# A DLRM tower on one core: the product's shared factor staged in PSUM, the opening reordered, the lookups spread

### What is the reference?

```python
e = stack([tbl_f[ids[:, f]] for f in range(39)], axis=1)      # 1024 x 39 x 16, float32
x = e
for W in (W0, W1):                                             # 128 outputs each
    inter = (x[:, :, None, :] * e[:, None, :, :]).reshape(B, last * 39, 16)
    x = einsum('bid,hi->bhd', inter, W)
    outs.append(x.sum(axis=-1))
h = concatenate([outs[0], outs[1], dense_ctx], axis=1)         # 272
h = maximum(h @ W_top1 + b_top1, 0)                            # 512
h = maximum(h @ W_top2 + b_top2, 0)                            # 256
y = h @ W_top3
```

### What was edited?

- ScalarE copies the factor that a product of `multiply` shares (copy 0, 2, then 3 of the items) to one PSUM bank, and VectorE reads it there; the other factor is read from SBUF as before. The three products of a chunk are of 2, 2 and 3 blocks, as before.
- ScalarE issues DMAs of unit 0 alone; SyncE issues all 21 of every other unit. Chunks from 24 on are also loaded two at a time.
- The opening is reordered: `dense` is loaded and multiplied first; W1 and the MLP's weights are loaded after the first units; the ids of the lookups go to the SBUF that W1 takes later.
- The lookups: two groups of four fields ahead of chunk 0, then one group in each of ten chunks, in columns of two gram banks that are free (their own bank goes to the staging). Tile 1's last two groups were ahead of chunk 0 before.
- `sum_squares` moves from after the first pair to beside `spread`; in the first four chunks `diagonal` comes ahead of `multiply`. Stores are counted on two semaphores, and some are issued a unit earlier.

```diff
-UNITS = [(c,) for c in range(8)] + [(c, c + 1) for c in range(8, 24, 2)] + [(c,) for c in range(24, ALL)]
+UNITS = [(c,) for c in range(8)] + [(c, c + 1) for c in range(8, ALL, 2)]
 UNIT_OF = {c: u for u, cs in enumerate(UNITS) for c in cs}
-SHARED = (0, 4, 5, 6, 7, len(UNITS) - 1)
+AHEAD = 5
+LEAD = 4
...
-        hot_ps = pb("hot_ps")
+        stage_ps = pb("stage_ps")
...
+        hot_cols = GROUP * PARTS * WIDTH
         gram_cols = BLOCKS * J * SB
+        hot_ps = [gram_ps[2 + n][:, gram_cols:gram_cols + hot_cols] for n in range(2)]
...
+            for dst, src in ((dense_sb[:], dense), (wtd_sb[:], wtd), (b1_sb[:], b1)):
+                sp.dma_start(dst, src).then_inc(dense_loaded, 16)
             for n, (lo, hi) in enumerate(BATCHES):
                 sp.dma_start(small_tab[:, first_slot[lo]:first_slot[hi], :],
                              small[:, first_slot[lo]:first_slot[hi], :]).then_inc(small_loaded[n], 16)
                 if n == 0:
-                    sp.dma_start(ids_rep, ids_small.to_broadcast([P, len(HOT_TILES), SMALL * P])).then_inc(ids_rep_loaded, 16)
-            for dst, src in ((dense_sb[:], dense), (wtd_sb[:], wtd), (b1_sb[:], b1)):
-                sp.dma_start(dst, src).then_inc(dense_loaded, 16)
+                    sp.dma_start(ids_rep[0], ids_small[:, 0, :].to_broadcast([P, SMALL * P])).then_inc(ids_rep_loaded[0], 16)
             for dst, src in ((w0[:], w0a), (w0_other[:], w0b), (ws[:], w0_squares)):
                 sp.dma_start(dst, src).then_inc(w0_loaded, 16)
-            sp.dma_start(w1_sb[:], w1).then_inc(w1_loaded, 16)
-            for dst, src in ((wt1_sb[:], wt1), (wt2_sb[:], wt2), (b2_sb[:], b2), (wt3_sb[:], wt3)):
-                sp.dma_start(dst, src).then_inc(mlp_loaded, 16)
             for u, unit in enumerate(UNITS):
-                store(u)
+                if u <= AHEAD:
+                    store(u)
+                if u >= AHEAD and u + 1 < len(UNITS) and UNITS[u][0] < CHUNKS * 2:
+                    store(u + 1)
+                elif u > AHEAD and UNITS[u][0] > CHUNKS * 2:
+                    store(u)
                 if unit[0] % CHUNKS == 0 and unit[0] // CHUNKS in HOT_TILES:
                     store_small(HOT_TILES.index(unit[0] // CHUNKS))
-                load(u, RUNS[0:SHARED_RUNS] if u in SHARED else RUNS)
+                load(u, RUNS[0:SHARED_RUNS] if u == 0 else RUNS)
+                if u == 0:
+                    for h in range(1, len(HOT_TILES)):
+                        sp.dma_start(ids_rep[h], ids_small[:, h, :].to_broadcast([P, SMALL * P])).then_inc(ids_rep_loaded[h], 16)
+                if u == 1:
+                    sp.wait_ge(ids_small_ready, len(HOT_TILES))
+                if u in (1, 2):
+                    part = slice((u - 1) * FIELDS // 2, u * FIELDS // 2)
+                    sp.dma_start(w1_sb[:, part, :], w1[:, part, :]).then_inc(w1_loaded, 16)
+                if u == 3:
+                    for dst, src in ((wt1_sb[:], wt1), (wt2_sb[:], wt2), (b2_sb[:], b2), (wt3_sb[:], wt3)):
+                        sp.dma_start(dst, src).then_inc(mlp_loaded, 16)
...
-            def share_load(u):
-                c = UNITS[u][-1]
-                act.wait_ge(stored, stores_before[u])
-                if c // CHUNKS in HOT_TILES:
-                    act.wait_ge(small_stored, 16 * CHUNKS * (HOT_TILES.index(c // CHUNKS) + 1))
-                if u == 0:
-                    act.wait_ge(items_cleared, 1)
-                if c >= SLOTS:
-                    act.wait_ge(pairs_done, 3 * (c - SLOTS + 1))
-                    act.wait_ge(spread_done, c - SLOTS + 1)
-                load_runs(act, UNITS[u], RUNS[SHARED_RUNS:])
+            def share_load():
+                act.wait_ge(*stores_before[0])
+                act.wait_ge(items_cleared, 1)
+                load_runs(act, UNITS[0], RUNS[SHARED_RUNS:])
+
+            def stage(c, n):
+                act.wait_ge(*loads_before[c])
+                if c >= 1 or n >= 1:
+                    act.wait_ge(pairs_done, 3 * c + n)
+                nc.scalar.copy(stage_ps[:], items[:, c % SLOTS, STAGED[n], :]).then_inc(staged, 1)
...
-            small_part(0, 0)
-            act.wait_ge(ids_rep_loaded, 16)
-            copy_ids(0)
-            small_part(0, 1)
-            small_part(1, 0)
-            small_part(1, 1)
-            small_part(2, 0)
-            small_part(2, 1)
-            for h in range(1, len(HOT_TILES)):
-                copy_ids(h)
             act.wait_ge(dense_loaded, 48)
             for n in range(2 * M1):
                 copy_dense(n)
-            share_load(0)
+            small_part(0, 0)
+            copy_ids(0)
+            for n in range(len(BATCHES)):
+                small_part(n, 1)
+                if n + 1 < len(BATCHES):
+                    small_part(n + 1, 0)
+            share_load()
+            for n in range(3):
+                stage(0, n)
+            for h in range(1, len(HOT_TILES)):
+                copy_ids(h)
             for c in range(ALL):
                 k, s = divmod(c, CHUNKS)
-                if c >= 2:
+                if c < LEAD:
+                    if c >= 2:
+                        for r in range(BANKS):
+                            copy_gram(c - 2, r)
+                    copy_x1(c)
+                    for n in range(3):
+                        stage(c + 1, n)
+                    continue
+                if c + 1 < ALL:
+                    stage(c + 1, 0)
+                copy_gram(c - 2, 0)
+                copy_gram(c - 2, 1)
+                if c + 1 < ALL:
+                    stage(c + 1, 1)
+                copy_gram(c - 2, 2)
+                copy_gram(c - 2, 3)
+                if c + 1 < ALL:
+                    stage(c + 1, 2)
+                else:
                     for r in range(BANKS):
-                        copy_gram(c - 2, r)
-                if c + 1 < ALL and UNIT_OF[c + 1] in SHARED:
-                    share_load(UNIT_OF[c + 1])
-                if k >= 1 and s == 1:
+                        copy_gram(c - 1, r)
+                if s == 1:
...
-            def multiply(c, m):
+            def multiply(c, n):
                 buf, slot = c % 2, c % SLOTS
-                if m == 1:
+                dve.wait_ge(staged, 3 * c + n + 1)
+                if n == 0:
                     dve.wait_ge(*loads_before[c])
                     if c >= 2:
                         dve.wait_ge(x1_done, c - 1)
-                    out_ps, first, count = pairs[:, buf, 0:2, :], 0, 2
-                    nc.vector.tensor_tensor(out_ps, items[:, slot, 0:1, :].to_broadcast([P, 2, COLS]),
-                                            items[:, slot, 0:2, :], ALU.mult).then_inc(pairs_done, 1)
-                else:
-                    at = 1 + FIRST_GROUP[m]
-                    nc.vector.tensor_tensor(pairs[:, buf, at:at + m, :],
-                                            items[:, slot, m:m + 1, :].to_broadcast([P, m, COLS]),
-                                            items[:, slot, 0:m, :], ALU.mult).then_inc(pairs_done, 1)
+                at, count = ((0, 2), (2, 2), (4, 3))[n]
+                nc.vector.tensor_tensor(pairs[:, buf, at:at + count, :], stage_ps[:, None, :].to_broadcast([P, count, COLS]),
+                                        items[:, slot, 0:count, :], ALU.mult).then_inc(pairs_done, 1)
...
+            dve.wait_ge(row_numbers_ready, 1)
+            for n in range(len(BATCHES)):
+                small_rests(n, 0)
+                small_rests(n, 1)
+            for n in range(EARLY_GROUPS):
+                one_hots(n)
+            for n in range(EARLY_GROUPS):
+                sum_group(n)
             dve.wait_ge(w0_loaded, 48)
             nc.vector.tensor_tensor(w0[:], w0[:], w0_other[:], ALU.add).then_inc(w0_ready, 1)
-            dve.wait_ge(row_numbers_ready, 1)
-            for n, (lo, hi) in enumerate(BATCHES):
-                small_rests(n, 0)
-                if n >= 1:
-                    for f in range(*BATCHES[n - 1]):
-                        one_hot(0, f)
-                small_rests(n, 1)
-            for f in range(*BATCHES[-1]):
-                one_hot(0, f)
-            for half in range(2):
-                sum_parts(0, half)
-            dve.wait_ge(ids_small_ready, len(HOT_TILES))
-            for m in range(1, MEMBERS):
-                multiply(0, m)
             diagonal(0)
+            for n in range(3):
+                multiply(0, n)
             for c in range(ALL):
+                group = c + EARLY_GROUPS
+                if c < LEAD:
+                    one_hots(group)
                 if c == ALL - 2:
                     add_hid1(c // CHUNKS - 1)
+                if c < LEAD and EARLY_GROUPS <= group - 1 < ALL_GROUPS:
+                    sum_group(group - 1)
                 if c + 1 < ALL:
-                    for m in range(1, MEMBERS):
-                        multiply(c + 1, m)
-                    diagonal(c + 1)
+                    if c < LEAD:
```

(109 more changed lines are left out.)

### What does the profiler show before the change?

One profiled execution on the slowest core, in us unless ns is written; L12 is line 12 of the kernel. 1 busy time (PEld: TensorE's weight loads), 2 busy tenths in 40 slices (PEclk: granted clock), 3 DMA queues, 4 the chain that ended last, 5 costly groups with the idle time before them and its releaser, 6 DMA issues.

```text
span 472.7 us, 10559 instructions
## 1 busy us (share of the span) xinstructions
PE 412.3 (87%) x4446; PEld 376.8 (80%) x4446; DVE 194.6 (41%) x232; ACT 97.4 (21%) x220; POOL 326.0 (69%) x277
## 2 busy tenths in 40 slices
PE   0059379968996999999999999999999999996977
PEld 0044168967995999999999999999999999995877
DVE  1392078665425860446054505442543343214000
ACT  3342101210111230222023103210321031101212
POOL 5777787788778787778788878887887787600000
PEclk9999999998997999999999999999999999997979
DMA  8974645553773838385626562644434344331000
GB/s 307 375 172 103 137 99 87 113 121 76 124 156 67 193 31 192 34 189 113 123 47 150 75 148 29 164 91 93 91 98 107 68 77 101 95 62 46 1 0 2
DMA packets 127985, 51.50 MB, mean 109 GB/s; under 512 B 105825, under 2 KB 110433, under 8 KB 127682
## 3 DMA queue, kind: packets, MB, share of 16 engines
q1 hardware_dynamic: 117050, 45.46, 41.2%
q0 software_dynamic: 8704, 2.25, 5.5%
q10 hardware_dynamic: 2184, 3.12, 2.2%
HBM read 44.75 MB, written 6.03 MB: 107 GB/s over the span
## 4 chain that ended last, share of the span: by engine, by line
PE 66%; POOL 15%; DMA 6%; SPq 5%; issue 5%; ACTq 1%; ACT 1%; DVE 0%; DVEq 0%
PE x_ps L606 32%; POOL emb L315 15%; PE misc_ps L641 13%; PE gram_ps L626 6%; PE x_ps L615 3%; PE gram_ps L593 3%; SPq L242 3%; PE misc_ps L657 3%; DMA emb<-table_dram,rows_sb 3%; DMA scratch<-emb 2%; SPq L255 1%; ACTq L242 1%; PE misc_ps L650 1%; PE misc_ps L649 1%; PE misc_ps L664 1%
## 5 line engine op out<-in xcount | busy, mean ns | idle before, releaser
L315 POOL DMA_INDIRECT emb<-table_dram,rows_sb x272 | 325.0, 1195 | 82.9 <-issue 81.4
L606 PE MATMUL x_ps<-w,pairs 128*128 128x128 f32 x1536 | 207.7, 288 | 0.9 <-ACT x_sb L356 0.8
L606 PEld LDWEIGHTS x_ps<-w,pairs 128*128 128x128 f32 x1536 | 186.9, 197 | 10.0 <-issue 2.7
L458 DVE TENSOR_TENSOR pairs<-items 128x1024 f32<-128x1024 f32 x64 | 92.4, 1484 | 0.0
L454 DVE TENSOR_TENSOR pairs<-items 128x1024 f32<-128x1024 f32 x32 | 39.2, 1224 | 99.8 <-DMA items<-scratch 71.9
L641 PE MATMUL misc_ps<-gram,w_sb 128*128 128x128 f32 x624 | 72.8, 279 | 1.1 <-DVE gram L514 1.1
L641 PEld LDWEIGHTS misc_ps<-gram,w_sb 128*128 128x128 f32 x624 | 72.1, 196 | 1.2 <-issue 1.2
L468 DVE TENSOR_TENSOR spread_e<-gram_ps,consts_sb 128x156 f32<-128x156 f32 x64 | 17.5, 315 | 118.5 <-PE gram_ps L593 118.5
L366 ACT COPY gram<-gram_ps 128x320 f32<-128x320 f32 x126 | 45.6, 455 | 51.1 <-PE misc_ps L650 37.1
L356 ACT COPY x_sb<-x_ps 128x512 f32<-128x512 f32 x32 | 18.7, 585 | 150.4 <-PE x_ps L606 150.4
L626 PE MATMUL gram_ps<-spread_e,x_sb 32*128 32x80 f32 x1024 | 37.8, 286 | 4.5 <-issue 2.3
(11 more groups left out here) (42 smaller groups left out, 132.9 us busy)
## 6 DMA issues: line engine op xcount, KB each, us to landing
items<-scratch SPq DMA_DIRECT2D x96, 144.0 KB
items<-scratch SPq DMA_DIRECT2D x140, 72.0 KB
emb<-table_dram,rows_sb POOLq DMA_INDIRECT x272
scratch<-emb SPq DMA_DIRECT2D x52, 72.0 KB
pairs<-ids_small_dram SPq DMA_DIRECT2D x1, 3072.0 KB, 10.7
items<-scratch ACTq DMA_DIRECT2D x36, 72.0 KB
w_sb<-w_dram SPq DMA_DIRECT2D x1, 2496.0 KB, 18.4
items<-scratch SPq DMA_DIRECT2D x8, 288.0 KB
```

Source lines behind the costliest of these rows:

```text
L315: pool.indirect_dma_start(out=emb[:, e, g, :], out_offset=None, in_=table, in_offset=bass.IndirectOffsetOnAxis(ap=rows_sb[:, c, g:g + 1], ...
L458: nc.vector.tensor_tensor(pairs[:, buf, at:at + m, :], items[:, slot, m:m + 1, :].to_broadcast([P, m, COLS]), items[:, slot, 0:m, :], ALU. ...
L606: mm = nc.tensor.matmul(x1_block(q), pairs[:, c % 2, 1 + g, q * P:(q + 1) * P], w0[:, g, :], start=(g == 0 and q % 2 == 0), stop=(g == GRO ...
```

### What were the times without the change?

| what | value |
|---|---|
| median of three runs | 477.64 us |
| profiled execution: its time, its span | 474.49 us, 472.7 us |
| TensorE (PE) busy | 412.3 us, 87% |
| VectorE (DVE) busy | 194.6 us, 41% |
| ScalarE (ACT) busy | 97.4 us, 21% |
| GpSimd (POOL) busy | 326.0 us, 69% |
| gathers (L315) on GpSimd | 272, 4.4 to 411.1 us; min 940, median 944, mean 1195, max 2505 ns; idle ahead of them 82.9 us, 81.4 of it issue |
| TensorE idle until items landed (L593) | 22.5 us, 5 times, longest 10.1 us |
| TensorE idle until a one-hot (L579) | 26.3 us, 3 times, longest 23.8 us |
| TensorE busy in 60:80, 80:100, 100:120, 120:140, 140:160 us | 17.23, 18.25, 16.16, 20.00, 15.49 us |
| TensorE busy in 200 to 400 us, granted clock | 40.00 us of every 40, 1.00 |
| chain that ended last, by engine | PE 66%, POOL 15%, DMA 6%, SPq 5%, issue 5% |

### Faster or slower?

Slower: a run takes 3.3% more time than it did.

The changed kernel takes 490.97 us (median of four, 486.97 to 494.26) against 476.12 us before (median of four, the three of the table above and one more): 1.0326 of the time before, 95% interval 1.0265 to 1.0388. The profiled execution took 493.13 us with a span of 491.2 us. It is slower.

What follows compares the result with a forecast made beforehand. TensorE was taken to bound the middle, with waits for items at both ends. From 477.6 us, less 28 for the opening and 12 for the end, plus 3 for the staging, came 441 us, range 428 to 458.

Steps and rivals of the forecast that it cites:

- The gathers: GpSimd's gathers beside two-SBUF-operand products: 68 us of excess from VectorE; PSUM staging moves the last from 412 to about 350 us.
- The end: Behind the last gathers: the last chunk's 5.57 us wait and the slow stretch go, last second layer about 442, gain 12 us.
- The opening: Start of the run: first product from 61.80 to about 40 us, tile 1's second layer at about 152, gain 28 us.
- The staging: ScalarE's 96 copies of 0.57 us and one alternating bank, 7.5 us a chunk: off the path, 3 us allowed.
- the forecast's rival: Middle: copy and product in turn take 9.6 us a chunk, TensorE waits 1.4 in each, about 483 us; slower: 0.03.
- The squares: Moving the squares: worth under 2 us, not entered in the sum.
- The middle: 200 to 400 us: TensorE is busy throughout and bounds the kernel, a tile taking 45.9 us.

### Why was the prediction wrong?

The kernel was forecast to fall from 477.6 to 441 us and took 490.97. The main cause of its being slower than before is the spreading of the lookups: the last lookup sums of tiles 2 and 3 come in chunks 6 and 10, SyncE cannot store them until then, and since it works in order, the loads of chunks 8 and 9 and of chunks 12 and 13 stand behind that store. SyncE's queue was still from about 135 to 152.9 and from 187.9 to 218.0 us, and TensorE idle for 11.8 and 12.1 us, with a granted clock of 0.74 and 0.89 in the windows around them, in which matmuls at the lower of the two levels (1.2 and 2.4 GHz) take longer. With four groups of lookups ahead of the first chunk in place of two, and each group's sum made between the one-hots, the kernel took 465.4 us, 25.6 less; with three groups 468.0. The second cause is the staging: with it alone taken out the kernel took 473.5 us, 17.5 less. The two do not add up, as with both undone it took 473.8 us. The 465.4 us is faster than before but still 24 us above the forecast. This rest comes in ahead of the second layer of tile 1, which in that kernel still stood at 184.8 us where 152 was said, by the pace of the first chunks and the staging.

- The gathers. The step was that products with two SBUF factors hold up GpSimd, and that one factor in PSUM frees it. Right: the mean gather fell from 1195 to 970 ns and the last one from 411 to 362 us, where about 350 was said; with four groups of lookups ahead it starts at 350.4 us. Taking the staging away alone brought the mean back to 1156 ns.
- The end. The step was 12 us won behind the last gathers. Right in kind, and 9.7 us from the second layer of tile 6 to the end. The 12 do not follow from the terms given: six tiles of 45.9 us from 179.84, less two thirds of a chunk's 8.2 us, put the last second layer at about 450 us and not at 442.
- The opening. The step was that the first product moves to about 40 us and that the second layer of tile 1 then comes at about 152 us instead of 179.8. The first half was right (38.99 us), the second is the step that failed: it came at 196.2 us, 44 late. The first reason is that the pace of chunks 1 to 4 was mis-sized: 11 to 12.5 us were said, their spreads came at 48.8, 65.9, 83.2 and 100.7 us, so 17 us apart. Issuing the loads of a chunk took 8.0 to 8.9 us there, as said. But the two halves of W1, which the change moved to the places just ahead of the stores of chunks 2 and 3, are not in the sum: the three stores of each took 3.1 and 3.9 us to issue, and the last of the three landed 5.4 and 5.3 us after its issue began, against 1.6 us of issue and 2.6 to the landing for chunk 1. SyncE does nothing while it waits for the landing. Ahead of chunk 4 stand 1.8 us of issue for the MLP's weights and 3.2 for stores of lookups. No run moved W1 back, so that it is the source is read from the order of the queue and not shown. With four groups of lookups ahead and the staging taken out as well, the second layer of tile 1 still came at 175.9 us, so that some 24 of the 44 us missed there are left to this opening, and 20 are the lookups and the staging.
- The lookups, the second reason for the late tile 1 and the reason for the late tile 2. The prediction looked at the loads and the gathers as the sources of a chunk's items and left out the third, the rows that the spread lookups write, though the diff changes when they are made.
- The staging. The step was that the copies and their waits are off the path, 3 us. It failed too: without the staging, and nothing else altered, the kernel took 473.5 us, 17.5 less. In the full middle it costs little, a tile takes 45.06 us with it and 44.33 without, so that the forecast's rival (copy and product in turn too long for a chunk, 1.4 us lost in each) is not what happened: TensorE is busy in 39.4 of 40 us there, and that the rival's 483 us lies nearer to the 491 is chance. It costs in the opening, where the staging copy of the next chunk is ordered behind the copy of this chunk's result, and where it makes VectorE's products of a chunk last 5.6 to 7.3 us instead of 4.0, ahead of the lookup sums that SyncE waits for. Putting ScalarE's copies of the gram banks ahead of the staging in the three chunks with long waits took 489.2 us, 2 less, which the scatter covers; so the hold-up of those copies is at most a small part of the 17.5. How the rest divides was not tried.
- The squares. Under 2 us were allowed for moving them. A tile without staging takes 44.33 us against 45.90 before, 1.6 us less for each tile of the full middle. The traces show the gain but no run moved the squares alone, so that they are its source is not shown.
- The middle did not bound the time as the sum had it. With the lookups in time and no staging the kernel took 473.8 us, as its chain then runs through the gathers (43% of the span), whose last starts at 402.0 us. So the idea behind the staging holds in this kernel: it is worth 8.4 us once the items come in time (473.8 against 465.4), and it cost 17.5 where they did not.

### What carries over to other kernels?

Before moving work "to where there is room", list everything that each later transfer waits for, and ask which queue, working in order, stands behind it: here work of 3 us a group, moved two chunks later, left the queue still for 18 and for 30 us. A load that follows its own store pays the landing of that store each time, so the spacing of a pipeline is issue plus landing, not issue alone, and a large load put ahead of such a store comes into that spacing: here a store landed 5.4 us after its issue behind a half of W1, and 2.6 us after it without. And two parts of a change should be taken apart together: alone, each of the two undone looked like the whole cause, and only the four kernels together, with neither, either and both undone, showed that the staging helps when the lookups are early and hurts when they are late.

### What did the runs show of the hardware?

- A gather of GpSimd takes 0.94 us alone and up to 2.50 us beside a VectorE product of two SBUF factors. The product itself is as long with one factor in PSUM: 1.22 us for two blocks and 1.76 for three, against 1.22 and 1.75 before.
- Sharing DMA issue with ScalarE can be the slower way. With four groups of lookups ahead and 12 of the 21 loads of chunks 4 to 7 issued by ScalarE, which takes 4.4 to 4.7 us of its queue each time, the kernel took 482.3 us; with all of them on SyncE it took 465.4. ScalarE came to the loads late, and its copies then waited for what it had just asked for.
- Three stores of a chunk, issued right behind a load of 1.2 MB in the same queue, had landed 5.4 and 5.3 us after the issue of the last began; without that load ahead it was 2.6 and 2.8 us.
- After a wait of 11.8 us eight matmuls of one line and shape took 1.89 us at 175.05 us and eight more 1.14 at 185.48 us, so that a hole of 12 us costs more than itself. The granted clock was 0.74 in 160:180 us and 1.00 in 180:200.
